# Mamba-style scan and routed experts: scan state held in PSUM, row quarters, chunk 0 among the last expert slots

### What does this kernel compute?

```python
xn = layernorm(x)                                  # x: (8, 2048, 1024) f32
z, xBC, dt = split(xn @ in_proj_w)                 # 2048, 2304, 32 columns
x_part, B, C = split(silu(causal_conv4(xBC)))      # 2048, 128, 128
dt = softplus(dt + dt_bias); A = -exp(A_log)
# for each t: state = state * exp(A*dt_t) + (x_t*dt_t) outer B_t;  y_t = state . C_t
y = y + x_part * D                                 # 32 heads of 64
g = y * silu(z)
attn = (g * rsqrt(mean(g**2) + EPS) * norm_w) @ out_proj_w
# each token also goes through the best 2 of 8 experts (1024x1024), softmax-weighted
out = x + attn + moe(xn)
```

### Which lines change?

The state stays in PSUM (`PA`, all 2048 columns): `state_half` accumulates into it, `state_decay` multiplies it in place, and ScalarE's `state_out` copies it to `S` for the next rows. The identity matmuls of `p_half` are gone. The rows go by quarters of 512 columns through the banks of `PT`, which quarters and transposes now share in turn; decay, skip and gate work in place on one tile `YG`. The quarters of chunk 0 are made among slots 33 to 36 and transposed ahead of slot 38; the x transposes of chunks 0 to 3 lie among the slots. `out_proj` is cut in pieces between the scan steps. The expert rows are added to `XC` by an accumulating DMA (for chunks 0 and 1 after the residual, else before it) in place of `expert_sum`. The last chunk is gated in halves. Buffers sit in freed expert weights.

```diff
-XT_AFTER = [25, 27, 29, 31]
+XT_AFTER = [23, 25, 27, 29, 37, 38]
+Y_AFTER = [33, 34, 35, 36]
...
             def chunk_z(c):
                 b = c % 3
                 if c == 0:
+                    e.wait_ge(e_mm, 32)
+                if c == 2:
                     e.wait_ge(e_mm, NSLOT)
                 if c >= 3:
                     e.wait_ge(gate, c - 2)
...
+            def add_sum(c):
+                b = c % NXC
+                if c < 2:
+                    e.wait_ge(o_ev, 2 * c + 2)
+                e.wait_ge(xc_ld[b], 16 * (c // NXC + 1))
+                e.wait_ge(y2_add[b], 16 * (c // NXC + 1))
+                e.dma_start(out=XC[b][:], in_=U[b][:], accum_op=ALU.add
+                            ).then_inc(u_add[b], 16)
...
+                if c + 3 < NCH:
+                    fetch_first(c + 3)
                 if c + 2 < NCH:
...
+                    add_second(c + 2)
+                if 1 <= c < 3:
+                    add_sum(c - 1)
+                if 2 <= c + 1 < NCH:
+                    add_sum(c + 1)
...
+                    if s == NSLOT - 1 and k == 4:
+                        x_transpose(3, 0)
+                        x_transpose(3, 1)
...
+            def state_half(c, h):
+                e.wait_ge(dtx, c + 1)
+                if c == 0:
+                    if h == 1:
+                        e.wait_ge(bt_ev, 2)
+                    e.wait_ge(e_ev, NSLOT - h)
+                else:
+                    e.wait_ge(s_ev, state_at(c - 1, h))
+                for j in range(2):
+                    o_ = h * 1024 + j * 512
+                    li = e.matmul(PA[:, o_:o_ + 512],
+                                  BTM[:, c * 128:(c + 1) * 128],
+                                  DTX[c % 2][:, o_:o_ + 512],
+                                  start=(c == 0), stop=True,
+                                  skip_group_check=True)
+                li.then_inc(p_mm, 1)
+            def y_quarter(c, i):
+                q = rows_of(c)[i]
+                e.wait_ge(dtx, c + 1)
+                if c == 0:
+                    e.wait_ge(g_ev, 4)
+                else:
+                    e.wait_ge(s_ev, state_at(c - 1, q // 2))
+                tp_wait(e, ("y", 4 * c + i))
+                dst = tpb(("y", 4 * c + i))
+                sl = slice(q * 512, (q + 1) * 512)
+                if c > 0:
+                    e.matmul(dst, CFM[:, c * 128:(c + 1) * 128],
+                             S[c % 2][:, sl], start=True, stop=False)
+                e.matmul(dst, GT[:, c * 128:(c + 1) * 128],
+                         DTX[c % 2][:, sl], start=(c == 0), stop=True
+                         ).then_inc(y_mm, 1)
+            def y_transpose(c):
+                for h in range(2):
+                    e.wait_ge(gate, c + 1 + (h if c == NCH - 1 else 0))
+                    tp_wait(e, ("yt", 2 * c + h))
+                    dst = tpb(("yt", 2 * c + h), True)
+                    for j in range(8):
+                        k = h * 8 + j
+                        li = e.transpose(dst[:, j * 128:(j + 1) * 128],
+                                         YG[c % 2][:, k * 128:(k + 1) * 128],
+                                         ident)
+                    li.then_inc(yt_tr, 1)
+            def out_proj(c, j, k0, k1):
+                if c == 0 and j == 0 and k0 == 0:
+                    e.wait_ge(z_ev, NZU)
+                    e.wait_ge(wo_cast, 16)
+                if c >= 1 and k0 == 0:
+                    e.wait_ge(o_ev, 2 * c - 1 + j)
+                for k in range(k0, k1):
+                    if k % 8 == 0 and j == 0:
+                        e.wait_ge(yt_ev, 2 * c + k // 8 + 1)
+                    li = e.matmul(PZ[:, j * 512:(j + 1) * 512],
+                                  GTT[c % 2][:, k * 128:(k + 1) * 128],
+                                  WOUT[:, k * D + j * 512:
+                                       k * D + (j + 1) * 512],
+                                  start=(k == 0), stop=(k == 15))
+                if k1 == 16:
+                    li.then_inc(o_mm, 1)
...
                     if s + 1 in XT_AFTER:
                         i = XT_AFTER.index(s + 1)
                         x_transpose(i // 2, i % 2)
+                    if s + 1 in Y_AFTER:
+                        y_quarter(0, Y_AFTER.index(s + 1))
+                else:
+                    y_transpose(0)
                 slot_expert(s)
...
+            state_half(0, 1)
+            out_proj(0, 0, 0, 8)
+            state_half(0, 0)
+            out_proj(0, 0, 8, 16)
+            y_quarter(1, 0)
+            y_quarter(1, 1)
+            out_proj(0, 1, 0, 4)
+            y_quarter(1, 2)
+            y_quarter(1, 3)
+            state_half(1, 0)
+            state_half(1, 1)
+            out_proj(0, 1, 4, 16)
+            y_transpose(1)
+            for c in range(2, NCH):
+                if c < NCH - 1:
+                    state_half(c, 0)
+                    if c > 2:
+                        state_half(c, 1)
                 else:
...
+                    out_proj(c - 1, 0, 0, 4)
+                y_quarter(c, 0)
+                y_quarter(c, 1)
+                if c == 2:
+                    out_proj(1, 0, 0, 4)
+                    state_half(2, 1)
+                    out_proj(1, 0, 4, 8)
+                elif c < NCH - 1:
+                    out_proj(c - 1, 0, 0, 8)
                 else:
...
+                    out_proj(c - 1, 0, 4, 8)
+                y_quarter(c, 2)
+                y_quarter(c, 3)
+                out_proj(c - 1, 0, 8, 16)
+                if c + 2 < NCH:
+                    x_transpose(c + 2, 0)
+                    x_transpose(c + 2, 1)
+                out_proj(c - 1, 1, 0, 12)
+                y_transpose(c)
+                out_proj(c - 1, 1, 12, 16)
+            out_proj(NCH - 1, 0, 0, 16)
+            out_proj(NCH - 1, 1, 0, 16)
...
+            def y_out(c, i):
+                q = rows_of(c)[i]
+                e.wait_ge(y_mm, 4 * c + i + 1)
+                if c >= 2:
+                    e.wait_ge(yt_tr, 2 * c - 2)
+                e.copy(YG[c % 2][:, q * 512:(q + 1) * 512],
+                       tpb(("y", 4 * c + i))).then_inc(yb_ev, 1)
+            def yt_out(c, h):
+                e.wait_ge(yt_tr, 2 * c + h + 1)
+                if c >= 2:
+                    e.wait_ge(o_mm, 2 * c - 2)
+                e.copy(GTT[c % 2][:, h * 1024:(h + 1) * 1024],
+                       tpb(("yt", 2 * c + h), True)).then_inc(yt_ev, 1)
+            def state_out(c, h):
+                e.wait_ge(s_dec, state_at(c, h))
+                sl = slice(h * 1024, (h + 1) * 1024)
+                e.copy(S[(c + 1) % 2][:, sl], PA[:, sl]).then_inc(s_ev, 1)
+            def square(c):
+                e.wait_ge(gate, c + 1 + (c == NCH - 1))
+                e.activation(SQJ[:], YG[c % 2][:], AF.Square,
+                             scale=float(DI ** -0.5),
+                             accum_out=SS[:, c:c + 1]).then_inc(ssq, 1)
...
+            square(0)
+            yt_out(0, 0)
+            yt_out(0, 1)
+            sx_out(3, 0)
+            sx_out(3, 1)
+            state_out(0, 1)
+            state_out(0, 0)
+            for i in range(4):
+                y_out(1, i)
+            yt_out(1, 0)
+            state_out(1, 0)
+            yt_out(1, 1)
+            state_out(1, 1)
+            square(1)
+            for c in range(2, NCH):
+                y_out(c, 0)
+                y_out(c, 1)
+                if c < NCH - 1:
+                    state_out(c, 0)
+                else:
+                    square(c - 1)
+                y_out(c, 2)
+                y_out(c, 3)
+                if c < NCH - 1:
+                    state_out(c, 1)
                 if c + 2 < NCH:
                     sx_out(c + 2, 0)
                     sx_out(c + 2, 1)
...
+                if c < NCH - 2:
                     square(c)
+                yt_out(c, 0)
+                yt_out(c, 1)
+            square(NCH - 1)
...
+            def state_decay(c, h):
+                e.wait_ge(p_mm, state_at(c, h))
+                sl = v3(PA[:, h * 1024:(h + 1) * 1024], 32)
+                e.tensor_tensor(sl, sl,
                                 mid(WST[:, c * NH:(c + 1) * NH], 32, NH),
...
+                                ALU.mult).then_inc(s_dec, 1)
             def decay_y(c, h):
...
+                e.wait_ge(yb_ev, rows_at(c, h))
+                sl = v3(YG[c % 2][:, h * 1024:(h + 1) * 1024], 32)
+                e.tensor_tensor(sl, sl,
                                 mid(EC[:, c * NH:(c + 1) * NH], 32, NH),
...
+                                ALU.mult)
+            def add_skip(c):
+                g = YG[c % 2][:]
+                e.drain()
+                e.tensor_tensor(g, g, XD[:], ALU.add)
             def gating(c):
                 b = c % 3
...
+                g = YG[c % 2][:]
                 e.wait_ge(sz_ld[b], 16 * (c // 3 + 1))
...
+                e.drain()
```

(216 more changed lines are left out.)

79 lines of the change are left out of this document (14 added, 65 removed).

### Where does the old version spend its time?

One profiled execution on the slowest core, in us unless ns is written; L12 is line 12 of the kernel. 1 busy time (PEld: TensorE's weight loads), 2 busy tenths in 40 slices (PEclk: granted clock), 3 DMA queues, 4 the chain that ended last, 5 costly groups with the idle time before them and its releaser, 6 DMA issues.

```text
span 644.4 us, 12119 instructions; the slowest of 8 cores (636.0 to 644.4 us)
## 1 busy us (share of the span) xinstructions
PE 607.8 (94%) x3742; PEld 312.7 (49%) x3742; DVE 428.2 (66%) x468; ACT 356.8 (55%) x442; POOL 171.2 (27%) x263
## 2 busy tenths in 40 slices
PE   1899999999799999989999989997899999999997
PEld 1755444444344444445555545543455555555543
DVE  3692787786999876703333332327789889889884
ACT  2465666959566667645555223322666666666662
POOL 4376322211221033022222212211532332232230
PEclk9999999999899999999999999998999999999999
DMA  8979999999999889858888554484987678586452
GB/s 188 298 241 189 169 212 204 214 200 206 198 194 206 176 146 199 204 150 253 256 269 253 162 149 131 120 160 136 287 250 205 192 227 242 175 245 188 142 163 106
DMA packets 70077, 127.28 MB, mean 198 GB/s; under 512 B 6976, under 2 KB 29760, under 8 KB 70016
## 3 DMA queue, kind: packets, MB, share of 16 engines
q0 software_dynamic: 21584, 46.49, 41.9%
q1 hardware_dynamic: 48432, 80.00, 38.2%
HBM read 112.66 MB, written 39.58 MB: 236 GB/s over the span
## 4 chain that ended last, share of the span: by engine, by line
PE 77%; DMA 7%; DVE 4%; ACT 4%; issue 4%; POOL 2%; DVEq 1%; ACTq 0%; POOLq 0%; SPq 0%
PE PA L1042 20%; PE PZ L1146 17%; PE PA L853 13%; PE PZ L876 10%; DMA sxd<-SXF 4%; PE PT L1022 2%; DMA WZ<-wz 2%; PE PT L1013 2%; PE PA L1112 2%; DVE ACC L1360 2%; PE PA L1106 2%; PE PT L1124 2%; PE PA L1087 2%; PE PA L1082 2%; DMA XF<-sxd 1%
## 5 line engine op out<-in xcount | busy, mean ns | idle before, releaser
L1360 DVE SCALAR_TENSOR_TENSOR ACC<-XB,CF,ACC 128x1024 f32<-128x1024 bf16 x108 | 138.1, 1284 | 43.3 <-ACT ACC L1201 37.1
L1042 PE MATMUL PA<-WE,XTT 128*128 x624 | 141.2, 379 | 1.9 <-ACT XTT L1281 1.5
L853 PE MATMUL PA<-XN,WT 128*128 128x512 bf16 x576 | 130.2, 379 | 0.0
L1583 DVE TENSOR_SCALAR YST<-PA,WSL 128x1024 bf16<-128x1024 f32 x39 | 50.1, 1284 | 114.9 <-PE PA L1042 100.3
L876 PE MATMUL PZ<-WZ,XN 128*128 128x512 bf16 x480 | 113.6, 383 | 6.7 <-ACT ZST L1219 5.5
L1146 PE MATMUL PZ<-WOUT,GTT 128*128 128x512 bf16 x512 | 115.2, 379 | 1.2 <-ACT GTT L1318 1.2
L1042 PEld LDWEIGHTS PA<-WE,XTT 128*128 128x128 bf16 x624 | 59.6, 98 | 67.0 <-issue 3.0
L853 PEld LDWEIGHTS PA<-XN,WT 128*128 128x128 bf16 x576 | 56.2, 98 | 67.0 <-issue 0.5
L1281 ACT COPY XTT<-PT 128x1024 bf16<-128x1024 bf16 x39 | 39.4, 1011 | 87.6 <-PE PT L1022 87.6
L1146 PEld LDWEIGHTS PZ<-WOUT,GTT 128*128 128x128 bf16 x512 | 49.4, 98 | 58.5 <-issue 1.9
L876 PEld LDWEIGHTS PZ<-WZ,XN 128*128 128x128 bf16 x480 | 45.9, 98 | 62.7 <-issue 10.9
(11 more groups left out here) (156 smaller groups left out, 692.3 us busy)
## 6 DMA issues: line engine op xcount, KB each, us to landing
WE<-we POOLq DMA_DIRECT2D x64, 256.0 KB, 17.7
ysd<-YST SPq DMA_DIRECT2D x39, 256.0 KB, 3.6
XR<-x SPq DMA_DIRECT2D x16, 512.0 KB, 21.3
sxd<-SXF SPq DMA_DIRECT2D x32, 256.0 KB, 12.2
WOS<-wo SPq DMA_DIRECT2D x16, 512.0 KB, 6.3
XF<-sxd SPq DMA_DIRECT2D x32, 256.0 KB, 7.6
SZ<-szd SPq DMA_DIRECT2D x16, 512.0 KB, 6.9
XC<-x SPq DMA_DIRECT2D x16, 512.0 KB, 5.0
```

What stands on the lines that cost most here:

```text
L853: li = e.matmul(PA[:, (n % 2) * 1024 + j * 512: (n % 2) * 1024 + (j + 1) * 512], WT[b][:, k * 128:(k + 1) * 128], XN[:, k * L + half * D + ...
L1042: li = e.matmul(PA[:, (s % 2) * 1024 + j * 512: (s % 2) * 1024 + (j + 1) * 512], XTT[s % 2][:, k * 128:(k + 1) * 128], WE[k][:, bass.ds(fi ...
L1360: li = e.scalar_tensor_tensor(ACC[b][:], XB[b][:, 4 - t:1028 - t], CF[:, C_CW + ft * 4 + t:C_CW + ft * 4 + t + 1], ACC[b][:], ALU.mult, AL ...
L1583: e.tensor_scalar(YST[s % 2][:], PA[:, (s % 2) * 1024:(s % 2 + 1) * 1024], WSL[:, s:s + 1], None, ALU.mult).then_inc(e_ev, 1)
```

### What were the times without the change?

| | before |
|---|---|
| times of three runs, us | 645.77, 643.92, 755.18 |
| median, us | 645.77 |
| profiled execution: own time / span of its slowest core, us | 645.91 / 644.4 |
| spans of the 8 cores, us | 636.0 to 644.4 |
| busy share of the span: TensorE / VectorE / ScalarE / GpSimd | 94% / 66% / 55% / 27% |
| mean granted TensorE clock, die 0 / die 1 | 0.994 / 0.998 |
| last chain by engine | TensorE 77%, DMA 7%, VectorE 4%, ScalarE 4% |

### Did it help?

The kernel now needs 0.54% less time.

| | before | after |
|---|---|---|
| median, us | 644.54 (16 runs) | 641.44 (16 runs) |
| ratio, 95% interval | | 0.9946 [0.9934, 0.9958] |
| span of the slowest core, profiled execution, us | 644.4 (core 7) | 639.0 (core 0; own time 640.58) |
| spans of the 8 cores, us | 636.0 to 644.4 | 628.5 to 639.0 |
| DMA moved, MB | 127.28 | 135.68 |

The kernel is 0.5% faster: 3 us, where 14 were forecast. Two of the 16 runs before and one after fell in a slower state of the chip (684 to 755 us); the ratio leaves them out.

A forecast was written before the change was run, and what follows sets the result against it. The prediction took TensorE to pace the scan. Gains of 8 us in the scan, 4 at the hand-over and 1.5 at the end, about 14 us less, gave 632 us, range 626 to 641.

The forecast's parts named there:

- The scan: Scan chunks: removing the identity matmuls saves 0.86 us a chunk, 12.0 us in 14 chunks, of which 8 remain.
- a loop of 11.6 us: Scan, quarters through transposes' copies until shared banks are free: about 11.6 us, giving back 0.3 us a chunk.
- ScalarE did not become the limit: Scan rival: ScalarE's in-order steps limit at over 12 us a chunk, time stays 645 us; within 2% had 0.39.
- The hand-over: Slots to scan: some 5 us idle and about 1 us slow clock; most idle time closes, 4 us gained.
- The waits that were looked for: Hand-over: chunks 1 and 2 still wait for their state, leaving 4 us gained; no separate size given.
- The end: Last chunk: gating it in halves, behind other projection work, gives 1 to 2 us.

### Why was the prediction wrong?

The main cause of the outcome is a wait at the hand-over that the prediction did not look for. The changed kernel has chunk 0 ready early, but the scale of that chunk is made by GpSimd, in order, behind five gathers of expert rows; the first of them waits for the last slot's store and takes 11.1 us to land. The scale was made at 466.7 us though its input was there at 439.9, and TensorE stood idle for 9.1 us before the projection of chunk 1. In the kernel before, the scale was ready at 462.0, behind three gathers, and the residual that needs it began only at 466.8, so nothing waited. With the two small steps of the scale put ahead of the gathers in the changed kernel, and nothing else, the kernel took 635.4 us, 6.0 less than the 641.4 of the change.

Point by point:

- The scan: the identity matmuls were to be worth 0.86 us a chunk, less 0.3 for a loop of 11.6 us that frees the shared banks. That TensorE paces the scan was right: a chunk went from 12.15 to 11.42 us, 0.73 less where 0.57 were forecast. No run shows the loop; a chunk of 11.42 us is shorter than it, and what holds back the other 0.13 us is not shown. That the scan came out near the forecast in all, 8.8 us against 8, is partly luck: 12 chunks gained 0.73 each, where 14 were to gain 0.57. With the identity matmuls put back into the changed kernel the chunk took 12.14 us and the kernel 649.8, which is 8.4 more. ScalarE did not become the limit: busy for 17.4 of 20 us, it still left TensorE the pace.
- The hand-over: most of the idle time was to close, with chunks 1 and 2 still waiting for their state, and 4 us to be gained. This is the step that failed. From 440 to 480 us TensorE stood idle for 12.0 us, against 4.8 in the kernel before. The waits that were looked for did cost little: 0.9 us for the gate of chunk 1 and 1.7 us for its state. But the sum went over TensorE, VectorE and ScalarE and left GpSimd's list out. The projection of chunk 1 began at 468.88 us, against 469.07 in the kernel before, so the whole head start was lost.
- The loss goes on behind the wait. The granted clock of the window 460 to 480, which holds the idle 9.1 us, was 0.74. From 468.88 to 473.5 us it was 0.50: the pieces that follow the wait run at the lower of the two levels, 1.2 GHz: two matmuls of 512 columns took 0.85 us at 470.75 where four took 0.86 at 481.35. Up to 473.5 us that cost some 2.5 us (4.85 us for 11 matmuls that take 2.4 us at the upper level).
- The end: gating the last chunk in halves was to give 1 to 2 us. It gave nothing that can be seen: TensorE stood still for 2.4 us of the last stretch before (19.43 busy of the 21.85 us from 620 to the end of the last residual) and for 2.4 us after (34.17 of the 36.56 from 600). The wait for the last copy (1.15 us) went, and a wait for VectorE's residual of 1.20 us came.

The sum that results: from the start of chunk 1's projection to the end of the last residual it took 172.8 us before and 167.7 after. Those 5.1 us are, within 0.1, 12 chunks at 0.73, or 8.8, less 2.5 for the slow clock and 1.3 for work of chunk 2 that the new order leaves for later (six matmuls of 512 columns). So the hand-over, forecast to gain 4 us, gained 0.2 and lost 3.8. The profiled cores differ (7 and 0), and the medians of all runs differ by 3.1 us.

A second point had no place in the sum: the expert sums moved from VectorE, which was not the limit (busy for 88 of the 100 us from 500 to 600, where TensorE was for all), to the transfers. In 500 to 600 us the software DMA queue (packets, MB, share of the 16 engines) has the first of these lines in the kernel before and the second in the changed one:

```profile
q0 software_dynamic: 1797, 4.20, 19.4%
```

```profile
q0 software_dynamic: 3187, 9.13, 41.6%
```

In the changed kernel itself, on its slowest core, no residual from 440 to 600 us waits for such a transfer; the longer wait comes first. The cost shows once that wait is cut: with the scales of chunks 0 and 1 both early, the residual of chunk 2 waited 7.1 us for its accumulating transfer and the kernel took 638.4 us; with the sums back on VectorE it took 634.35. In both of these the scale of chunk 1 stood ahead of the accumulating gathers and held them until its own input was there, at 461.9 us in the first, so a part of the 7.1 us can come from that order. Adding the expert rows of chunks 2 and 3 too only after their residual did not help (639.9 us, the same ratio to the kernel before within the noise): the wait moved to the loads of x. With the wait for the scale cut, two versions come to 634 to 635 us, near the 632 forecast: the scale of chunk 0 alone early, and the scales of chunks 0 and 1 early with the sums on VectorE. The other 2 us or so have two likely places, which no run separates: the end of the kernel, where nothing was gained, and what idle time is left between 440 and 500 us.

The Trainium skill, "PSUM — Partial Sum Buffer", section "Engine vs sequencer instructions", says that the queues of ScalarE, VectorE and GpSimd are strictly first in, first out. The trace agrees: GpSimd's ready steps on the scale stood 26.8 us behind gathers that waited. The same skill, "DMA: Bandwidth & Descriptors", section "Issuing engines are not separate DMA queues", says that transfers started by ScalarE, SyncE or GpSimd run on the same 16 DMA engines. The traces agree: with both scales early, the share of these engines from 500 to 600 us is 1.01 with GpSimd's accumulating transfers and 0.80 with the sums on VectorE.

### What carries over to other kernels?

When a change starts a stage earlier, follow every input of its first two or three steps back through every engine's list, the engines with little busy time too: an engine busy for 29% of the span held TensorE for 9 us with two instructions of under 1 us. Small steps that others wait for belong ahead of transfers that wait themselves, in any list that is worked in order, as long as their own input is there by then: the scale of chunk 0 put first gained 6.0 us, while the scale of chunk 1, whose sum of squares was not ready, held the gathers behind it. And before work is moved to the DMA engines to relieve an engine, read from the windows whether that engine is the limit and what share the DMA engines have left.

### What was not expected of the hardware?

- Decaying in place in PSUM cost VectorE no more than decaying from PSUM into SBUF: 1224 ns for 128x1024 f32 to f32, against 1222 ns for the same shape into bf16 before.
- Adding 128x1024 bf16 into f32 by an accumulating transfer is not free for the DMA engines. Between 500 and 600 us, with nine such transfers, the software queue took 41.6% of the time of the 16 engines, or 41.6 us of them all, against 19.4 in the kernel before and 25.2 in the run with the sums back on VectorE: 1.8 to 2.5 us each. Each also held GpSimd for about 1.5 us. VectorE's add took 1.225 us.
- VectorE at 95.4% of a window of 100 us did not slow a chain through it that TensorE paces: the chunk stayed within 0.02 us.
